# Layer norm and routing of a chunk spread over two later chunks, with turned rows, logits and counts in the decay and input banks

**Profiler page.** How to read it: one execution, slowest core, us unless ns; L and a number is a source line. 1 busy time by engine, 2 the same in 40 slices (tenths; PEclk the granted TensorE clock), 3 DMA queues, 4 the chain that set the end, 5 groups by cost and what they waited for, 6 DMA issues and landing times. The chain is left out here.

```text
span 1036.7 us, 17829 instructions
## 1 busy us (share of the span) xinstructions
PE 749.6 (72%) x5348; PEld 478.3 (46%) x5349; DVE 590.6 (57%) x1124; ACT 472.5 (46%) x791; POOL 491.0 (47%) x427
## 2 busy tenths in 40 slices
PE   2144576858658777567685824899888999999994
PEld 1011132323223233132331323777776888888884
DVE  6999675774967649776476561444443333333331
ACT  2333354254353453534425222666554546556551
POOL 3477575476685665865757621212222223223232
PEclk8555695585875857787558656999998999999998
DMA  6999301020020100201001013334442333333312
GB/s 218 267 259 261 97 21 41 10 68 26 26 73 16 62 32 21 72 22 33 30 1 38 26 41 99 93 94 123 123 108 61 52 53 46 46 51 49 53 21 30
DMA packets 63979, 74.23 MB, mean 72 GB/s; under 512 B 5895, under 2 KB 57646, under 8 KB 63664
## 3 DMA queue, kind: packets, MB, share of 16 engines
q1 hardware_dynamic: 51632, 57.90, 20.5%
q0 software_dynamic: 12288, 15.58, 9.1%
HBM read 31.44 MB, written 43.52 MB: 72 GB/s over the span
## 5 line engine op out<-in xcount | busy, mean ns | idle before, releaser
L706 POOL DMA_INDIRECT out<-arena x64 | 102.5, 1602 | 300.0 <-DVE arena L1397 270.5
L667 POOL TENSOR_TENSOR weights<-weights,arena 128x512 f32<-128x512 f32 x128 | 178.9, 1398 | 63.3 <-DVE weights L1137 48.1
L1648 PE MATMUL bank<-arena,weights 128*128 128x256 f16 x512 | 145.7, 285 | 24.8 <-DVE weights L1153 21.4
L1378 DVE SCALAR_TENSOR_TENSOR arena<-arena 128x512 f16<-128x512 f32 x128 | 88.6, 692 | 129.4 <-ACT arena L891 129.2
L1480 PE MATMUL bank<-arena 64*128 64x256 f16 x256 | 65.4, 348 | 113.2 <-ACT arena L784 60.5
L887 ACT ACTIVATE arena<-bank 128x512 f32<-128x512 f32 x128 | 76.7, 599 | 154.4 <-PE bank L1650 150.3
L1649 PE MATMUL bank<-arena,weights 128*128 128x256 f16 x512 | 144.9, 283 | 0.0
L1650 PE MATMUL bank<-arena,weights 128*128 128x256 f16 x512 | 144.6, 282 | 0.0
L1526 PE MATMUL ybank<-weights,sel 128*32 128x512 f32 x512 | 103.8, 897 | 0.0
L643 POOL TENSOR_TENSOR weights<-weights,arena 128x504 f32<-128x504 f32 x55 | 69.9, 1271 | 62.2 <-DVE weights L1131 60.5
L784 ACT ACTIVATE arena<-bank 128x504 f32<-128x504 f32 x84 | 49.6, 590 | 105.1 <-PE bank L1480 102.1
(11 more groups left out here) (260 smaller groups left out, 1693.5 us busy)
## 6 DMA issues: line engine op xcount, KB each, us to landing
dispatch_rows<-weights SPq DMA_DIRECT2D x18, 1192.5 KB, 18.8
arena<-in_w SPq DMA_DIRECT2D x64, 256.0 KB, 3.6
arena<-dispatch_rows SPq DMA_DIRECT2D x33, 265.0 KB, 2.8
out<-rows SPq DMA_DIRECT2D x8, 512.0 KB, 3.2
weights<-in_a_log SPq DMA_DIRECT2D x1, 2048.0 KB, 11.1
weights<-level_scratch SPq DMA_DIRECT2D x1, 1024.0 KB, 5.9
out<-arena POOLq DMA_INDIRECT x64, 3.8
weights<-in_w_inT SPq DMA_DIRECT2D x2, 256.0 KB, 3.0
```

The lines of the kernel that those rows point to most:

```text
L667: g.tensor_tensor(pair, pair, c_sb[c % 2].unsqueeze(1).to_broadcast([P, 2, PAIRS]), ALU.mult).then_inc(odd_p, 1)
L706: g.indirect_dma_start(out=out, out_offset=bass.IndirectOffsetOnAxis(tok_i[s][:, k:k + 1], 0), in_=y_sb[s][:, k, :], in_offset=None, compu ...
L1378: v.scalar_tensor_tensor(h_lo[s][:, 2 * b:2 * b + 2, :], g_sb[b].rearrange(pair, j=2), H_UP, h_hi[s][:, 2 * b:2 * b + 2, :], ALU.mult, ALU ...
L1648: mm(o, wh, x_T[s][:, 0, c, :], start=(c == 0), stop=False)
```

**Starting point.**

| | us |
|---|---|
| time, median of 3 runs (lowest to highest) | 1035.47 (1032.36 to 1041.52) |
| profiled execution, its time | 1038.77 |
| profiled execution, its span | 1036.7 |
| busy: PE, DVE, POOL, ACT | 749.6, 590.6, 491.0, 472.5 |

**Computes.**

```python
h = level_emb[levels] * 0.15
r = _layernorm(h); xz = r @ w_in.T + b_in; x_ssm, z = split(xz); z = silu(z)
dt = softplus(x_ssm @ w_dt.T + b_dt); Bm, Cm = x_ssm @ w_B.T + b_B, x_ssm @ w_C.T + b_C
state = exp(A * dt) * state + dt * Bm * x_ssm          # per step of the sequence
y = sum(state * Cm) + D * x_ssm
y = (y * z) @ w_out.T + b_out
h = h + layernorm(y + r) * gamma + beta
x2 = _layernorm(h); logits = x2 @ router_w.T           # 8 experts, top 2, gates
pos = cumsum(onehot) - 1; keep = pos < C               # C = 1280 rows per expert and choice
out = h + sum_k gate_k * expert_k(x2)                  # gelu(x2 @ w1[e]) @ w2[e], kept rows only
```

**Modification.** The steps of a chunk's end are set to later values of q and continue into the second chunk after it; the sends move to the third. Turned rows become two items of the decay bank, logits and counts one item each of the two input banks, taken in one fixed order with the scan's items. The decay ring in SBUF has 4 slots instead of 5 (its room goes to the turned rows). `STARTS` of experts 3 to 7 moves from 3, 5, 7, 9, 11 to 6, 8, 10, 12, 14, and 5 rounds of tiles instead of 4 are unrolled.

```diff
-        ARING, CRING = 5, 4
+        ARING, CRING = 4, 4
-        STARTS = [0] * FIRST_LATE + [PIECES // LATE_PER_STEP * k + 3 for k in range(EXPERTS - FIRST_LATE)]
-        PEELED = 4
+        STARTS = [0] * FIRST_LATE + [PIECES // LATE_PER_STEP * k + 6 for k in range(EXPERTS - FIRST_LATE)]
+        PEELED = 5
+        def item_bank(kind, n, k):
+            return bbank[b_at[kind, n, k] % 2]
+        L_STEP, N_STEP = 39, 43
+        AFTER_A = (("C", 0, 0), ("Z", 9, 0), ("Z", 15, 1), ("T", 37, 0), ("T", 38, 1))
+        AFTER_B = (("L", L_STEP, 0), ("N", N_STEP, 0))
-        S_GATE, S_STATS1, S_GAMMA, S_H = (23, 6), (10, 11, 11, 12), 13, 17
-        S_STATS2, S_NORM2, S_LOW, S_CHOOSE, S_PLACE = 19, 22, 27, 30, 36
-        A_STD1, A_STD2, A_NORM2, A_HIGH, A_TURNED = 16, 24, 25, 27, (28, 30)
-        T_PROJECT, T_BASE, T_TURN, T_LOGITS, T_COUNT = (8, 9, 11, 11), 17, (26, 28), (29, 31), 36
+        S_GATE, S_STATS1, S_GAMMA, S_H = (23, 7), (12, 13, 14, 15), 16, 23
+        S_STATS2, S_NORM2, S_LOW = 25, 32, 43
+        S_CHOOSE, S_PLACE = 2 * (L_STEP - PG) + 3, 2 * (N_STEP - PG) + 3
+        A_STD1, A_STD2, A_NORM2, A_HIGH = 20, 31, 37, 40
+        T_PROJECT, T_BASE = (9, 10, 11, 12), 20
-            for c in range(NCHUNK + 2):
-                body(c, c < NCHUNK, 1 <= c <= NCHUNK, c >= 2)
+            for c in range(NCHUNK + 3):
+                body(c, c < NCHUNK, 1 <= c <= NCHUNK, 2 <= c <= NCHUNK + 1)
-                    if prev2 and g_ >= P_SEND and pairs:
-                        send(c - 2, *pairs.pop(0))
+                    if c >= 3 and g_ % 2 == 1:
+                        send(c - 3, *pairs.pop(0))
+            def bank_free(kind, n, k):
+                at = b_at[kind, n, k]
+                if at >= 2:
+                    kind, n, k = B_ORDER[at - 2]
+                    if kind == "B":
+                        pe.wait_ge(scan_done, n + 1)
+                    elif kind == "L":
+                        pe.wait_ge(logit_taken, n + 1)
+                    else:
+                        pe.wait_ge(cnt_taken, n + 1)
             def expand_b(c, g):
-                wait(pe, scan_done, n_ - 1)
+                bank_free("B", n_, 0)
```

More of the change, by code:

```diff
@@ L192, in program @@
         rows4 = sb("rows4", [P, TILES, HID])
-        x2T = [x.rearrange("p (j c t) -> p j c t", j=2, c=2) for x in (v_sb[:, CHUNK:], spare[:, 1536:2048])]
+        x2T = [x.rearrange("p (j c t) -> p j c t", j=2, c=2) for x in (spare[:, 1536:2048], spare[:, 2048:2560])]
         payload = [sb("payload", [P, TILES, XW]), spare[:, 0:TILES * XW].rearrange("p (j w) -> p j w", j=TILES)]
@@ L325, in program, with logit_bank, count_bank @@
         pre = ps("pre", [P, TILES * HID])
-        logit_ps = pre[:, 0:TILES * NE].rearrange("p (j e) -> p j e", e=NE)
-        cnt_ps = pre[:, 64:192].rearrange("p (k f) -> p k f", k=2)
         xTp16 = misc[:, :].bitcast(f16).rearrange("p (l c t) -> p l c t", l=2, c=2)
+        def item_bank(kind, n, k):
+            return bbank[b_at[kind, n, k] % 2]
+        def logit_bank(cp):
+            return item_bank("L", cp, 0)[:, 0:TILES * NE].rearrange("p (j e) -> p j e", e=NE)
+        def count_bank(cp):
+            return item_bank("N", cp, 0)[:, 0:2 * P].rearrange("p (k f) -> p k f", k=2)[:, :, 0:TILES * 2 * NE]
         yb = [ybank, pre[:, 0:CHUNK], pre[:, CHUNK:2 * CHUNK]]
@@ L350, in program @@
         even_v, even_p, odd_p = sem("even_v"), sem("even_p"), sem("odd_p")
[L351 to L356, removed]
+        pre_ready, hb_ready, var1, std1, t1_ready, h_ready = [
+            sem(k) for k in ("pre_ready", "hb_ready", "var1", "std1", "t1_ready", "h_ready")]
+        var2, std2, nrm2, x2_ready, hi_ready, logit_taken = [
+            sem(k) for k in ("var2", "std2", "nrm2", "x2_ready", "hi_ready", "logit_taken")]
+        hot_ready, cnt_taken, route_done, h_stored = [
+            sem(k) for k in ("hot_ready", "cnt_taken", "route_done", "h_stored")]
         scattered = [sem(f"scattered{k}") for k in range(2)]
@@ L363, in program, with after_decay, after_input @@
             sem(f"f_{k}") for k in ("tp", "xT", "h", "g", "hi", "lo", "y", "tg", "gate", "meta", "ys", "out")]
[L368 to L373, removed]
+        STEPS = (NCHUNK + 3) * PG
+        NG = NCHUNK * PG
+        T_SUM = 4
+        L_STEP, N_STEP = 39, 43
+        AFTER_A = (("C", 0, 0), ("Z", 9, 0), ("Z", 15, 1), ("T", 37, 0), ("T", 38, 1))
+        AFTER_B = (("L", L_STEP, 0), ("N", N_STEP, 0))
+        def after_decay(n):
+            return [(kind, (n - at) // PG, k) for kind, at, k in AFTER_A
+                    if (n - at) % PG == 0 and 0 <= (n - at) // PG < NCHUNK]
+        def after_input(n):
+            return [(kind, (n - at) // PG, k) for kind, at, k in AFTER_B
+                    if (n - at) % PG == 0 and 0 <= (n - at) // PG < NCHUNK]
+        A_ORDER = [item for n in range(STEPS) for item in ([("A", n, 0)] if n < NG else []) + after_decay(n)]
+        B_ORDER = [("B", 0, 0)] + [item for n in range(STEPS)
+                                   for item in ([("B", n + 1, 0)] if n + 1 < NG else []) + after_input(n)]
+        a_at = {item: k for k, item in enumerate(A_ORDER)}
+        b_at = {item: k for k, item in enumerate(B_ORDER)}
         VEC_EVEN = [4, 9, 14]
@@ L380, in evens @@
             return len(group_list) * c + sum(1 for k in group_list if k < g)
-        S_GATE, S_STATS1, S_GAMMA, S_H = (23, 6), (10, 11, 11, 12), 13, 17
-        S_STATS2, S_NORM2, S_LOW, S_CHOOSE, S_PLACE = 19, 22, 27, 30, 36
-        A_STD1, A_STD2, A_NORM2, A_HIGH, A_TURNED = 16, 24, 25, 27, (28, 30)
-        T_PROJECT, T_BASE, T_TURN, T_LOGITS, T_COUNT = (8, 9, 11, 11), 17, (26, 28), (29, 31), 36
-        P_SEND = 6
-        T_SUM = 4
+        S_GATE, S_STATS1, S_GAMMA, S_H = (23, 7), (12, 13, 14, 15), 16, 23
[3 more added lines that the diff above has]
+        T_PROJECT, T_BASE = (9, 10, 11, 12), 20
         EARLY_CHUNKS = 6
@@ L660, in mul_odd @@
                 if g_ == 0:
-                    pool.wait_ge(a_copied, XPER * c + C_POS + 1)
+                    pool.wait_ge(a_copied, a_at["C", c, 0] + 1)
                 if g_ in VEC_EVEN:
@@ L777, in decay_a @@
                 n_ = PG * c + g
-                act.wait_ge(a_ready, XPER * c + xpos(g) + 1)
+                act.wait_ge(a_ready, a_at["A", n_, 0] + 1)
                 if n_ == PG:
@@ L799, in copy_c, with copy_turned @@
                 wait(act, odd_p, PG * (c - 1))
-                act.wait_ge(a_ready, XPER * c + C_POS + 1)
+                act.wait_ge(a_ready, a_at["C", c, 0] + 1)
                 A(c_sb[c % 2], abank[:, 0:PAIRS], ACT.Copy).then_inc(a_copied, 1)
             def copy_z(c, half):
-                act.wait_ge(a_ready, XPER * c + Z_POS[half] + 1)
+                act.wait_ge(a_ready, a_at["Z", c, half] + 1)
                 wait(act, v_done, 2 * c + half)
                 A(z_sb, abank[:, :], ACT.Copy, scale=1.0 / (TAB_UP * TAB_UP)).then_inc(a_copied, 1)
+            def copy_turned(cp, k):
+                act.wait_ge(a_ready, a_at["T", cp, k] + 1)
+                if cp:
+                    act.wait_ge(b_ready, b_at["L", cp - 1, 0] + 1)
+                A(x2T[k], abank[:, :].rearrange("p (j c t) -> p j c t", j=2, c=2), ACT.Copy).then_inc(a_copied, 1)
             def weight_hi(t):
@@ L833, in end_op @@
                     A(x_hi[cp % 2], rows4[:, :, :], ACT.Copy, scale=X_UP).then_inc(hi_ready, 1)
[L834 to L840, removed]
             def body(c, main, prev, prev2):
                 for q in range(GROUPS):
-                    if main:
[L845 to L854, removed]
+                    if q % 2 == 0:
+                        if main:
+                            decay_a(c, q // 2)
+                        for kind, cp, k in after_decay(PG * c + q // 2):
+                            if kind == "C":
+                                copy_c(cp)
+                            elif kind == "Z":
+                                copy_z(cp, k)
+                            else:
+                                copy_turned(cp, k)
+                    elif main:
+                        copy_ca(c, q // 2)
+                    if main:
                         if not prev:
                             table_op(q)
-                    if main:
                         for k, t in enumerate(early_pieces(c)):
@@ L860, in body @@
                                 weight_hi(t)
+                    if prev2:
+                        end_op(c - 2, q + GROUPS)
                     if prev:
@@ L1124, in scan @@
                 n_ = PG * c + g
-                dve.wait_ge(a_copied, XPER * c + xpos(g) + 1)
-                dve.wait_ge(b_ready, n_ + 1)
+                dve.wait_ge(a_copied, a_at["A", n_, 0] + 1)
+                dve.wait_ge(b_ready, b_at["B", n_, 0] + 1)
                 before = last_user(n_, RING0, RING)
@@ L1130, in scan @@
                     dve.wait_ge(sum_done, before // 2 + 1)
```

(88 more changed lines are left out.)

**Estimate beforehand.** No engine was full in the scan phase; single-stream engines waiting for one another at the end steps set the pace. 1035 - 35 (scan phase) + 10 (end stretch) - 20 (tiles) = 990 us, range 955 to 1026.

**After the run.** Run time went down by 8.9%.

The changed kernel takes 937.59 us (median of 4 runs, 936.17 to 940.69) against 1033.91 us (median of 4 runs, 1022.32 to 1041.52): a ratio of 0.9106, with a 95% interval of 0.9026 to 0.9187. It is some 96 us faster; 990 us (955 to 1026) was forecast. The profiled execution of the changed kernel took 936.17 us, its span is 934.4 us.

What follows compares the result with a forecast made beforehand.

Steps and rivals of the forecast that it cites:

- The gain of the scan phase: Scan phase: more groups between producer and consumer remove most end-step waits, net 5 us per chunk over 7 chunks, 35 us.
- two waits of VectorE: Scan phase: per chunk VectorE waits 4.6 us for logits and 3.6 us for the residual's product; nearly all should go.
- two of TensorE: Scan phase: per chunk TensorE waits 3.0 us for the gate and 2.3 us for the chosen experts; nearly all should go.
- the new bank order: Scan phase: two logits or count items per chunk break the input banks' alternation, so the next group's inputs wait; 1.5 us each.
- That waits overlap: Scan phase: the listed end-step waits overlap in part, one reason to take only 5 us net per chunk.
- Two readings of the rows: Scan phase: VectorE needs about 47 us of each chunk, and is the busiest engine in each 60 us stretch.
- The cost of logits and counts in the input banks: Scan phase: two such items per chunk make the next group's inputs wait for the scan before, 1.5 us each.
- The end stretch: About 50 us, grows by 10 us: chunk 6's choice and placing fall into it, some 25 short dependent VectorE steps.
- The tiles: Tile phase: three tiles more slack remove about 20 us, if earlier experts have rows enough to fill tiles until later starts.
- The waits for late weights: Tiles: TensorE waits 21.4 us for late weights, five times, once per expert; the later starts remove about 20 us.
- Empty tiles: Tiles: too few rows before the later starts bring empty tiles, about 12.5 us each, three +38 us; chance a third.

**Why the prediction was wrong.**

The direction was right, the time was 52 us too high, and most of that is one term. The main cause of the gain is the distance that the new places of the end steps put between producer and consumer: with all of them put back, sends included, and everything else of the change kept, the kernel took 1025.24 us instead of 937.59 us, and the scan phase (first scan to last) 548.4 us instead of 456.4 us. The second cause is the later tile starts: with those alone put back it took 967.82 us.

- **The gain of the scan phase, forecast as 35 us, was 76.6 us** (533.0 to 456.4 us, from one trace of each kernel; the traces differ by 104.3 us in all, the medians by 96): 10.9 us a chunk over 7 chunks, not 5. This is the step that failed. The prediction listed two waits of VectorE (logits, residual's product) and two of TensorE (gate, chosen experts), 13.5 us a chunk, and took them down to 5 for overlap and for the new bank order; no row gave the size of that discount. It also left out VectorE's wait for the output product, 22.3 us from 130 us on. From there to the last scan VectorE's three end-step waits were 28.2 + 25.5 + 22.3 = 76.0 us before and 0.2 us after; the scan's own waits grew from 58.8 to 66.4 us, and VectorE's busy time fell by 9 us. That the three waits add up to nearly the gain is in part luck, since the next point shows that such waits do not add up.
- **That waits overlap was right, for single ones.** Taking the logits three half groups (steps of the schedule) earlier brought back 23.8 us of VectorE's waits and cost 5.5 us of scan phase; one square root three half groups earlier brought back 21.3 us of ScalarE's waits and cost 9.8 us. With all steps back the cost was 92.0 us. The first half alone (gate to residual) cost 35.7 us, with 75.2 us of waits back, and the second half alone (second norm to placing) 34.5 us. So one close step is made up in large part, and a whole half of them is not. Whether the waits of the engines that run ahead, TensorE and ScalarE, weigh more than VectorE's stays open, as do 21.8 of the 92.0 us, which belong to the sends or to the halves together.
- **TensorE's clock in the scan phase is a part of the account that no run separates.** From 130 us on its mean granted clock was 0.69 before and 0.78 after, and its busy time fell from 312.1 to 284.3 us for nearly the same count of matmuls (1684 and 1696); with all steps back it was 0.65 and 330.7 us. Between executions of one kernel the time did not follow the mean clock: with the former order on TensorE they took 923.78 us at 0.806 and 926.63 us at 0.869. Whether the faster matmuls made a share of the gain or only followed from the shorter waits stays open.
- **Two readings of the rows were off.** By GpSimd's count VectorE needs some 48.6 us of a chunk, not 47, and in the second 60 us stretch TensorE (43.85 us) and not VectorE (42.03 us) was the busiest. Neither changes the sum.
- **The cost of logits and counts in the input banks, 1.5 us each, 21 us in all, was not measured by itself.** The wait that it named shows: TensorE's waits for a bank that a scan still held were 18.4 us before and 31.5 us after, from 130 us on. With the end steps at their former places the rest of the change (items, order of the expansions, shorter ring) made the scan phase 15.4 us longer than it was before. At the new places the order alone, inputs ahead of decays, costs 13.9 us: with the former order the kernel took 925.29 us.
- **The end stretch, forecast as +10 us, was +3.9 us** (54.8 to 58.7 us). The reason given, that the choice of chunk 6 now falls into it too, was wrong: the logits of the last two chunks were copied in it before as well, at 581.8 and 611.2 us, and VectorE has 126 instructions in it instead of 121, 30.6 us of work instead of 27.1.
- **The tiles, forecast as -20 us, were -31.6 us.** The waits for late weights (those of experts 3 to 7), 21.4 us in five, went as forecast. What was missed is what follows a wait: in the first 150 us of tiles TensorE's mean granted clock was 0.92 with the waits and 0.97 without, a mean over the levels of 1.2 and 2.4 GHz, and over all the tiles the same matmuls kept it busy 10.1 us less. The Trainium skill's page "TensorE: Matmul & The Clock Gate" (HAM oscillation — how this bites in real kernels) says that waits between bursts of matmuls can throw the array back to its lower level, so that the next burst starts slowly; the trace agrees: behind a wait of 4.41 us the granted clock was 0.50, and the first product's matmuls took 282 to 285 ns with the waits and 274 to 276 ns without.
- **Empty tiles, given a third, did not come:** 32 tiles ran in both kernels.

The Trainium skill's page "Perfetto Trace Analysis" (Optimization Strategy) advises to take the gaps of the engine that is to be sped up, in the stretch at hand, and ask of each what ended it. The trace agrees as far as it goes: all of VectorE's gaps together, and not two of them, show the wait for the output product that the prediction left out. That the sum of such gaps gives the time is not shown by any run here.

**What to carry to other kernels.**

Where several engines run one stream each in program order, go through all the idle time of the engine that carries the phase before a change of the schedule is sized; four picked waits, with a discount that no row gave, made less than half of it. Do not take the length of a wait as its price either: 23.8 us of it cost 5.5 us here, and 75.2 us cost 35.7 us, because other waits shrank and, in the first case, VectorE's busy time too. A wait that TensorE no longer has also gives back the clock behind it: here 10.1 us less busy time beside 21.6 us less idle time.

**What the runs showed of the hardware.**

TensorE's clock in the tiles fell behind waits of at most 4.4 us each. In the kernel before it was 1.00 from 660 to 667 us, with TensorE busy throughout; TensorE then waited 4.41 us, up to 672.62 us, and the clock was 0.50 from 674 to 677 us and 1.00 again from 680 to 690 us. Behind the other four waits it was 0.63 (701.7 to 704 us), 0.50 (730 to 733 us), 0.50 (757 to 760 us) and 0.50 (785 to 788 us). With five such waits the mean granted clock over the first 150 us of tiles was 0.92 before and 0.91 with the tile starts put back in the changed kernel; with the waits gone it was 0.97.
